# A recommender tower on one core: the MLP's second product from rounded parts and rests, and the half chunk loaded by two transfers

**Profile.** The page is one execution under the profiler, slowest core; times in us unless marked ns, Lnnn a source line. Parts: engine busy times, 40 slices in busy tenths (PEclk is TensorE's granted clock), DMA queues, the critical chain, the costliest instruction groups (busy, mean ns, idle before and its releaser), DMA issues.

```text
span 621.9 us, 7339 instructions
## 1 busy us (share of the span) xinstructions
PE 603.4 (97%) x2010; PEld 378.7 (61%) x2010; DVE 544.3 (88%) x507; ACT 351.6 (57%) x447; POOL 516.5 (83%) x324
## 2 busy tenths in 40 slices
PE   4897999999999999999999999999999999999998
PEld 1554566666666666666766666666666666666553
DVE  1567998989899998989899998989899998989652
ACT  4335647465565657566665657556665657556323
POOL 6695989989898999989898998989898999739160
PEclk9999999999999999999999999999999999999999
DMA  9769462817354471917345371916445281802000
GB/s 225 241 204 331 159 240 50 325 40 286 99 181 178 122 260 41 330 42 264 121 159 199 99 281 36 332 48 243 138 156 206 78 298 35 317 37 69 0 0 0
DMA packets 75276, 100.63 MB, mean 162 GB/s; under 512 B 15841, under 2 KB 30689, under 8 KB 75266
## 3 DMA queue, kind: packets, MB, share of 16 engines
q1 hardware_dynamic: 65568, 94.57, 43.7%
q10 hardware_dynamic: 4578, 4.66, 2.7%
q0 software_dynamic: 5120, 1.29, 1.6%
HBM read 94.10 MB, written 6.39 MB: 162 GB/s over the span
## 4 chain that ended last, share of the span: by engine, by line
PE 89%; DMA 4%; POOL 3%; issue 2%; ACT 1%; DVE 1%; SPq 0%; ACTq 0%; DVEq 0%
PE acc L794 41%; PE acc L804 30%; PE acc L809 16%; POOL gathered L362 3%; DMA x_scratch<-gathered 2%; PE split L879 1%; DMA gathered<-tables,rows_now 1%; DMA x_pairs<-x_scratch 1%; PE split L816 1%; ACT xk_sb L482 0%; DVE split L641 0%; DMA ids_sb<-ids 0%; ACT prod_hi L477 0%; PE xk_ps L884 0%; ACT xk_ps L482 0%
## 5 line engine op out<-in xcount | busy, mean ns | idle before, releaser
L371 POOL TENSOR_TENSOR plain<-x_pairs,xk_sb 128x1024 f32<-128x1024 f32 x144 | 341.6, 2399 | 37.3 <-ACT xk_sb L482 36.4
L477 ACT CAST prod_hi<-split 128x1024 fp32r<-128x1024 f32 x219 | 222.0, 1015 | 188.2 <-DVE split L641 178.6
L794 PE MATMUL acc<-plain,w_plain 128*128 128x512 f32 x608 | 284.2, 592 | 0.0
L650 DVE TENSOR_TENSOR prod_lo<-split,prod_hi 128x1024 fp32r<-128x1024 f32 x219 | 262.3, 1222 | 14.0 <-ACT prod_hi L477 13.7
L641 DVE TENSOR_TENSOR split<-x_pairs,xk_ps 128x1024 f32<-128x1024 f32 x219 | 257.8, 1222 | 18.9 <-ACT xk_ps L482 15.6
L804 PE MATMUL acc<-prod_hi,w_lo 128*128 128x512 f32 x438 | 230.1, 525 | 3.6 <-ACT prod_hi L477 3.6
L362 POOL DMA_INDIRECT gathered<-tables,rows_now x160 | 154.1, 963 | 39.3 <-issue 34.1
L794 PEld LDWEIGHTS acc<-plain,w_plain 128*128 128x128 f32 x608 | 114.8, 189 | 88.9 <-issue 77.1
L804 PE MATMUL acc<-prod_hi,w_hi 128*128 128x512 f32 x406 | 159.8, 394 | 0.0
L809 PE MATMUL acc<-prod_lo,w_hi 128*128 128x512 f32 x438 | 136.1, 392 | 2.0 <-DVE prod_lo L650 1.9
L804 PEld LDWEIGHTS acc<-prod_hi,w_lo 128*128 128x128 f32 x438 | 82.6, 188 | 51.9 <-issue 37.7
(11 more groups left out here) (43 smaller groups left out, 92.2 us busy)
## 6 DMA issues: line engine op xcount, KB each, us to landing
x_pairs<-x_scratch SPq DMA_DIRECT2D x62, 1024.0 KB, 6.9
x_pairs<-x_scratch SPq DMA_DIRECT2D x16, 768.0 KB, 8.9
x_scratch<-gathered SPq DMA_DIRECT2D x16, 360.0 KB, 2.8
x_pairs<-x_scratch SPq DMA_DIRECT2D x16, 256.0 KB
gathered<-tables,rows_now POOLq DMA_INDIRECT x160, 5.8
x_other<-x_scratch SPq DMA_DIRECT2D x32, 80.0 KB
x_pairs<-x_scratch SPq DMA_DIRECT2D x4, 512.0 KB, 5.5
x_other<-x_scratch SPq DMA_DIRECT2D x16, 96.0 KB
```

What stands on the lines that cost most here:

```text
L371: nc.gpsimd.tensor_tensor(plain[:, plain_buffer(g), 0:k, :], x0_pairs[:, parity, c:c + k, :], over_chunks(xk[:, parity, :], k), ALU.mult). ...
L477: nc.scalar.copy(prod_hi[:, buf, 0:k, :], split[:, psum_buffer(g), 0:k, :]).then_inc(hi_ready, 1)
L650: nc.vector.tensor_tensor(prod_lo[:, buf, 0:k, :], split[:, psum_buffer(g), 0:k, :], prod_hi[:, buf, 0:k, :].bitcast(F32), ALU.subtract).t ...
L794: last = nc.tensor.matmul(out, w_plain[layer][:, g, j, :], plain[:, slot, j, :], start=start, stop=(n == len(groups) - 1 and j == k - 1))
```

**Starting point.**

| what | before |
|---|---|
| median of 3 runs | 624.49 us (623.96 to 625.51) |
| the profiled execution | 624.09 us |
| its span | 621.9 us |
| TensorE matmul (PE) busy | 603.4 us, 97% |
| VectorE (DVE) busy | 544.3 us, 88% |
| ScalarE (ACT) busy | 351.6 us, 57% |
| GpSimd (POOL) busy | 516.5 us, 83% |
| granted TensorE clock | 1.00 |

**Reference program.**

```python
# e: 39 embeddings of 16 numbers for each of 512 rows of the batch
x0 = xk = e                                   # (512, 39, 16)
for idx, (W, b) in enumerate(params):         # three layers, 128 outputs each
    z = relu(einsum('bhd,bkd,hks->bsd', x0, xk, W) + b)
    # layers 0 and 1: the first 64 outputs feed the next layer, the others are "direct"
    # layer 2: all 128 are direct
z = sum over d of the direct outputs          # (512, 256)
h = concatenate([z, dense_ctx], axis=1)       # (512, 272)
h = maximum(h @ W_top1 + b_top1, 0)           # (512, 512)
h = maximum(h @ W_top2 + b_top2, 0)           # (512, 256)
y = h @ W_top3                                # (512, 1)
```

**Change tried.**

- W_top2 is rounded by ScalarE into `wt2_hi` and its rest made by VectorE in `wt2_lo`, in buffers of the last tile that have come free.
- The relu of h1 is written rounded (`h1_hi`) from the unrounded `h1`; VectorE makes the rest `h1_lo`, for two blocks ahead of the last block's addition, for two behind it.
- h2 is lo*hi + hi*hi + hi*lo. Both halves take blocks 0 to 2 first, then both take block 3.
- The half chunk's load is two transfers of 64 partitions in place of one that reads its 64 rows twice.

```diff
+        HALF_INC = 32
...
+        SPARE_GROUP = S[1] + S[2] - SPLIT_RING
+        wt2_hi, wt2_lo = (prod[:, SPLIT_RING - 1].rearrange("p a (b n) -> p (a b) n", n=H2)
+                          for prod in (prod_hi, prod_lo))
+        h1_hi, h1_lo = (prod[:, 0:2].rearrange("p a b n -> p (a b) n") for prod in (prod_hi, prod_lo))
...
# load_quad, on SyncE's queue
-                sp.dma_start(x0_pairs[:, parity, HALF_CHUNK, :],
-                             bass.AP(tensor=a.tensor,
-                                     offset=a.offset + (QUAD_ROW[q] + STEP * (HALF_CHUNK % QUAD)) * N,
-                                     ap=[[0, P // HALF], [N, HALF], [1, N]])
-                             ).then_inc(half_in[parity], 16)
+                for half in (slice(0, HALF), slice(HALF, P)):
+                    sp.dma_start(x0_pairs[half, parity, HALF_CHUNK, :],
+                                 bass.AP(tensor=a.tensor,
+                                         offset=a.offset + (QUAD_ROW[q] + STEP * (HALF_CHUNK % QUAD)) * N,
+                                         ap=[[N, HALF], [1, N]])
+                                 ).then_inc(half_in[parity], 16)
...
# ScalarE, after the last tile
+            act.wait_ge(mlp_loaded, 16 * 4)
+            act.wait_ge(split_used, S_START + S_TILE * (TILES - 1) + (SPARE_GROUP + 1))
+            nc.scalar.copy(wt2_hi, wt2_sb).then_inc(wt2_rounded, 1)
             evacuate2(TILES - 1, (TILES - 1) % 2, S_START + S[1] + S[2] + S_TILE * (TILES - 1))
-            act.wait_ge(mlp_loaded, 16 * 4)
             for m in range(H1 // P):
                 act.wait_ge(h1_added, m + 1)
-                nc.scalar.activation(h1[:, m, :], h1[:, m, :], ACT.Relu).then_inc(h1_relu, 1)
+                nc.scalar.activation(h1_hi[:, m, :], h1[:, m, :], ACT.Relu).then_inc(h1_relu, 1)
...
# VectorE: the wait for the half chunk
-                        dve.wait_ge(half_in[parity], quads)
+                        dve.wait_ge(half_in[parity], halves)
...
# VectorE, after the last tile's last rest
+            nc.vector.tensor_tensor(wt2_lo, wt2_sb, wt2_hi.bitcast(F32), ALU.subtract).then_inc(wt2_split, 1)
             sum_over_d(1, direct2, last, acc_read[2], TILES, direct2_free)
+            def add_h1(m):
                 dve.wait_ge(h1_ready, m + 1)
                 nc.vector.tensor_tensor(h1[:, m, :], acc_h1[m], dense_h1[:, m, :], ALU.add).then_inc(h1_added, 1)
+            def split_h1(m):
+                dve.wait_ge(h1_relu, m + 1)
+                nc.vector.scalar_tensor_tensor(h1_lo[:, m, :], h1[:, m, :], 0.0, h1_hi[:, m, :].bitcast(F32),
+                                               ALU.max, ALU.subtract).then_inc(h1_split, 1)
+            for m in range(H1 // P - 1):
+                add_h1(m)
+            for m in range(H1 // P - 2):
+                split_h1(m)
+            add_h1(H1 // P - 1)
+            for m in range(H1 // P - 2, H1 // P):
+                split_h1(m)
...
# TensorE, after h1
+            def h2_rounded(m, blocks):
+                for c in blocks:
+                    pe.wait_ge(h1_relu, c + 1)
+                    for w in (wt2_lo, wt2_hi):
+                        nc.tensor.matmul(acc_h2[m], w[:, c, m * P:(m + 1) * P], h1_hi[:, c, :],
+                                         start=(c == 0 and w is wt2_lo), stop=False)
+            def h2_rest(m, blocks):
+                for c in blocks:
+                    pe.wait_ge(h1_split, c + 1)
+                    last = nc.tensor.matmul(acc_h2[m], wt2_hi[:, c, m * P:(m + 1) * P], h1_lo[:, c, :],
+                                            start=False, stop=(c == H1 // P - 1))
+                return last
+            early, late = range(H1 // P - 1), range(H1 // P - 1, H1 // P)
+            pe.wait_ge(wt2_split, 1)
             for m in range(H2 // P):
-                for c in range(H1 // P):
-                    if m == 0:
-                        pe.wait_ge(h1_relu, c + 1)
-                    last = nc.tensor.matmul(acc_h2[m], wt2_sb[:, c, m * P:(m + 1) * P], h1[:, c, :], start=(c == 0),
-                                            stop=(c == H1 // P - 1))
-                last.then_inc(h2_ready, 1)
+                h2_rounded(m, early)
+                h2_rest(m, early)
+            for m in range(H2 // P):
+                h2_rounded(m, late)
+                h2_rest(m, late).then_inc(h2_ready, 1)
```

More of the change, by code:

```diff
@@ L217, in build @@
         direct01_free, direct2_free = sem("direct01_free"), sem("direct2_free")
+        wt2_rounded, wt2_split, h1_split = sem("wt2_rounded"), sem("wt2_split"), sem("h1_split")
         h1_ready, h1_added, h1_relu, h2_ready, h2_relu = sem("h1_ready"), sem("h1_added"), sem("h1_relu"), sem("h2_ready"), sem("h2_relu")
@@ L256, in build @@
         QUAD_INC = 16
+        HALF_INC = 32
         STORED_INC = 32
+        SPARE_GROUP = S[1] + S[2] - SPLIT_RING
+        assert split_buffer(SPARE_GROUP, (TILES - 1) % 2) == SPLIT_RING - 1
+        wt2_hi, wt2_lo = (prod[:, SPLIT_RING - 1].rearrange("p a (b n) -> p (a b) n", n=H2)
+                          for prod in (prod_hi, prod_lo))
+        h1_hi, h1_lo = (prod[:, 0:2].rearrange("p a b n -> p (a b) n") for prod in (prod_hi, prod_lo))
         block = ctx.enter_context(nc.Block())
@@ L694, in tile @@
                 quads = at(dve, half, QUAD_INC, QUAD_INC)
+                halves = at(dve, half, HALF_INC, HALF_INC)
                 next_quads = at(dve, half, QUAD_INC, QUAD_INC * (1 + parity))
@@ L764, in _ @@
             rest(2, S[2] - 1, S_START + S_TILE * last, S[1] + S[2] - 1, last % 2)
+            dve.wait_ge(mlp_loaded, 16 * 4)
+            dve.wait_ge(wt2_rounded, 1)
+            nc.vector.tensor_tensor(wt2_lo, wt2_sb, wt2_hi.bitcast(F32), ALU.subtract).then_inc(wt2_split, 1)
             sum_over_d(1, direct2, last, acc_read[2], TILES, direct2_free)
-            for m in range(H1 // P):
+            def add_h1(m):
                 dve.wait_ge(h1_ready, m + 1)
                 nc.vector.tensor_tensor(h1[:, m, :], acc_h1[m], dense_h1[:, m, :], ALU.add).then_inc(h1_added, 1)
+            def split_h1(m):
[9 more added lines that the diff above has]
+                split_h1(m)
         @block.tensor
```

**Outcome.** Change in run time: -0.66%.

| | before | after |
|---|---|---|
| median | 624.93 us (4 runs, 623.96 to 625.51) | 620.57 us (4 runs, 619.95 to 621.59) |
| ratio | | 0.9934, 95% interval 0.9918 to 0.9949 |
| the profiled execution | 624.09 us | 621.59 us |
| its span | 621.9 us | 619.4 us |
| TensorE matmul busy | 603.4 us | 602.9 us |

The change is 4.4 us faster by the medians.

A forecast was written before the change was run, and what follows sets the result against it. TensorE was taken to bound the kernel, leaving its idle time at the start and the chain at the end to win: 624.5 - 1.1 (end) - 3.1 (start) = 620.3 us, range 618.6 to 622.9.

The forecast's parts named there:

- The slow transfer sits on two of the sixteen engines: Start, 39.4 to 43.5 us: the half chunk's transfer, two entries outermost, looks confined to two DMA engines at some 50 GB/s.
- The store of tile 1 waits behind it: Start: tile 1's store, issued behind the half chunk's transfer, takes 10.64 us to land, at 44.55 us.
- the rival that the store is slow of itself: Start: the store is slow without the transfer, so only the end gains, 623.3 us; within 0.3% was given 0.14.
- The store lands about 4 us earlier, and VectorE's own work then sets the pace and leaves 1.3 us of TensorE's 4.4 us of waits: Start: with 64 rows per transfer, tile 1's store lands about 4 us earlier; of 4.4 us of waits, 3.1 us won.
- the forecast term: Start: the new half chunk load was to win 3.1 us.
- Nothing changes in later tiles: Tiles after the start: loads land well ahead, so the new load changes nothing there.
- The MLP's second layer gains 1.35 us of TensorE's time, 1.1 us with a wait: End: 24 rounded passes at 0.23 us, 5.5 us, replace 16 in 6.87 us; block 2 may wait 0.2 us.
- The rounded weights and the rests of h1 are made in time: End: weights made during layer 2; h1's rests, about 0.7 us each, end near 613.5 us, before late blocks need them.
- The ways to a slower kernel: Half loads at full rate delay the gathers while the MLP's rests reach TensorE late: 625.5 us; slower was given 0.03.

**Why the prediction was right, and where a size was off.**

The main cause of the 4.4 us is at the start: the half chunk's one transfer of tile 0 had two entries outermost and ran at about 50 GB/s, an eighth of the 363 to 391 GB/s that the engines moved between 36.0 and 36.7 us, so the store of tile 1, issued behind it, landed 10.6 us after its issue. Tile 1's data came late, and TensorE waited 4.4 us in all behind VectorE and ScalarE between 45 and 100 us; with the change it waited 1.7 us. The new load alone gave 3.3 us (622.0 against 625.28 us), and in tile 0 alone 2.5 us (622.8 us), which is not told apart from it. The rest, 1.1 us, is the MLP's second layer.

- *The slow transfer sits on two of the sixteen engines.* What the runs show is the busy share of a tenth and the rate of an eighth, and what brings them: two outermost entries without a repeated row kept the time (625.3 us against 625.1), and 128 outermost entries in one transfer gave 2.7 us (622.45 us, against 625.12). No view names the engines, so that they are two is read from the rate, an eighth of that of sixteen, and not shown. The Trainium skill has a rule to this ("DMA: Bandwidth & Descriptors", "Rules for kernel authors"): an outermost dimension of fewer than 16 entries confines a transfer to at most so many engines. The trace agrees with it: about 50 GB/s with two entries outermost, and no such stretch with 128. The same section advises against two transfers to disjoint halves of the partitions and for one over all 128. Where the one is spread over 128 rows the runs are in line with that, as it (ratio 0.9957) and two transfers of 64 rows (0.9938) are not told apart; two transfers win here over one only where the one has two entries outermost.
- *The store of tile 1 waits behind it.* Right: with the slow transfer issued behind the store, tile 1's loads began at 40.3 us instead of 44.6, and the kernel took 622.75 us against 625.28. So the rival that the store is slow of itself falls (its price was put at 623.3 us; 624.5 less 1.1 is 623.4).
- *The store lands about 4 us earlier, and VectorE's own work then sets the pace and leaves 1.3 us of TensorE's 4.4 us of waits.* The way was right, two sizes were off (when the store lands, and how long the loads behind it take), and the engine named for what is left was the wrong one in part. The store landed at 41.9 us instead of 44.55, 2.65 us earlier in the profile and not 4. A likely reason, not tested, is that the 256 KB and the store's own bytes still have to pass, now on all engines, which were full until 39.8 us. VectorE's work did not follow on at once: it still waited 2.48 us for tile 1's first chunks, which landed 6.57 us after their issue instead of 5.31. Of TensorE's waits 1.7 us are left, in two. The shorter, 0.41 us, is what the loads still cost; it was gone in three other kernels, among them the one with the new load in tile 0 alone, where VectorE had these chunks at 47.9 us. The longer one, 1.2 to 1.3 us between 59 and 64 us, stood in every kernel measured, whether VectorE had the chunks at 47.9 or at 52.3 us. It is for ScalarE's rounding, which began at 59.88 us, right behind five relus that held ScalarE from 56.54 to 59.86 us; VectorE's product for it was ready at about 59.1 us. So 1.3 us left was the right size, by ScalarE's order of work as much as by VectorE's. As it stays, these waits can give 3.1 us at most, and a store 2.65 us earlier in place of 4 already gave 2.7 us of them. That the two wrong sizes did so little harm is in part luck. The load alone measured 3.3 us, in an interval of 2.9 to 4.8 us (0.47% to 0.77% of 625.28), so the forecast term is near its lower end.
- *Nothing changes in later tiles.* Right as far as the runs tell: TensorE is busy 509.2 us of 510 between 80 and 590 us before and 508.9 after, so its idle time there was 0.8 us in all, and the slow transfer kept in 15 of 16 tiles cost nothing that stands clear of the noise (622.8 us against 622.0).
- *The MLP's second layer gains 1.35 us of TensorE's time, 1.1 us with a wait.* Right in sum: 1.10 us on the chain of waits, and 1.1 us with that part alone (624.14 us against 625.28, in an interval of 0.7 to 2.2 us). The 24 rounded passes ran at the 0.23 us forecast. The make-up was a little other than told: the wait for block 2's rest took 0.14 us (three rests in 0.82 us against 0.68 for the next three), and the first half's relu (0.70 us) now falls under the second half's last three passes, so y starts 5.70 us after h2 and not 6.86.
- *The rounded weights and the rests of h1 are made in time.* Right: VectorE makes the rest of the weights at 599.65 us (1.22 us), done 8.7 us before h2 begins at 609.58, and its last rest of h1 ends at 612.0 us, while the last block's products begin at 613.8 and the first with that rest at 614.3.
- *The ways to a slower kernel.* None came. The gathers were not held up by the two loads: the last one ahead of the store took 5.92 us before and 5.93 us with the new load alone (6.37 us with the whole change), and the kernel was faster.

Two profiles alone would have misled: they differ by 2.5 us, since TensorE's first layer ended 1.6 us later in the one of after, in a stretch that the change does not touch and that differs from profile to profile. The medians and each part alone set this right.

**What to carry to other kernels.**

Look at the tail of a burst of loads: a stretch of tenths near 1 at a constant low rate (here 50 GB/s of nearly 400) can be one transfer on few engines, and what is queued behind it lands late. To test it, issue that transfer behind its neighbour, or give it an outermost dimension of many rows; a repeat put outermost is better made two transfers, as here. Where an engine is busy nearly throughout, a slow load counts only where there is no slack ahead of it, here at the start, so read the rate there and not the mean of the span. At the tail, add up the chain of waits before and after: its 1.10 us were what the runs gave. And before forecasting how much of a wait goes, find the part that has another cause: here 1.3 us of it stayed in every kernel.

**What the runs showed that was not expected.**

The end of TensorE's first layer differs by 1.6 us and more between profiles, though its instructions are the same: ScalarE got the result at 33.42 us in the profile of before and at 35.16 us in that of the MLP's change alone. Each kernel has one profile, so that the execution and not the kernel makes the difference is not shown; the 17 runs of before beside it spread from 624.15 to 627.59 us, which is wide enough for it. So two profiles can differ by as much as a whole part of this change gives.

The late store of before held up ScalarE as well, by 3.77 us, and through it VectorE by 2.34 us, as the timeline of before shows:

```profile
44.57 0.20 ACT L518 COPY rows_now<-row_table 128x10 int32<-128x10 int32 x1 [3.77 <-DMA x_scratch<-gathered]
45.72 1.22 DVE L650 TENSOR_TENSOR prod_lo<-split,prod_hi 128x1024 fp32r<-128x1024 f32 x1 [2.34 <-ACT prod_hi L477]
```

TensorE waited for neither, as its first wait behind 45 us ended at 53.60 us.

The issue of a transfer does not always take the same time: the half chunk's took SyncE's queue 1.83 us in tile 0 and 0.59 us, the median, over all tiles of the kernel before. What makes it longer is open.
